# Factors of a pairwise-product layer from gathered rows in memory instead of from selection matmuls, with all seven weight chunks in three passes

## The edit

The selection matmuls, the three bf16 parts and the vector transposes go. GpSimd gathers 36 fields of a step with nine indirect DMAs of 128 rows, and the other three fields for four steps at once with three more: 39 gathers per 128 elements. The sync queue writes them field by field to a scratch of rows in device memory (three DMAs a step, one of which repeats the first 24 fields behind a row of zeros), and ten DMAs a step read them back: `first`, each field on three partitions, and `z`, seven chunks of 120 rows of 2 KB, where row 3f+k of chunk c holds field f+7k+c. Up to three steps of `z` are kept. VectorE multiplies in place, in four pieces of one, two, two and two chunks; all seven chunks are rounded by ScalarE, subtracted by VectorE and multiplied in three fp32r passes. The transposes of x1 and their copy now stand at the head of the next step, ahead of the first rounding on ScalarE. The perceptron's blocks are spread over four steps. The new function `top_blocks_in` gives the blocks of a step; `top_layers` and `end_top` use two PSUM banks of their own in turn.

```diff
--- before.py
+++ after.py
@@ -24,28 +24,36 @@
...
-QUADS = 4
-SLOTS = 10
 GROUP = 4
 GROUPS = STEPS // GROUP
...
+MAIN, EXTRA = 36, 3
+SLOTS = MAIN * STEP // P
+GATHERS = EXTRA + GROUP * SLOTS
+EMBS = 6
 NM = NF + 1
...
-PRODUCTS = NF * (NF + 1) // 2
-CHUNKS = -(-PRODUCTS // P)
-SMALL_AT = 2
-SMALL = PRODUCTS - (CHUNKS - 1) * P
-FULL = [c for c in range(CHUNKS) if c != SMALL_AT]
-SPLIT = (0, 1, 3, 4)
...
-AHEAD = 3
-RING = 7
-EMBS = 3
+AGAIN_P = 96
+ROWS = NM + AGAIN_P * SLOTS // STEP
+SCRATCH = 4
+BANDS = 3
+CHUNKS = 7
+K = NM * BANDS
+PIECES = ((0,), (1, 2), (3, 4), (5, 6))
+SPLIT = 4
+SPLIT_CHUNKS = sum(len(p) for p in PIECES[:SPLIT])
+NP = len(PIECES)
+ZS = 3
+SHARES = ((0, 32), (32, 40))
...
-        rest = sb("rest", [P, D, SLOTS])
-        parts = sb("parts", [P, D, 32], BF16)
-        x3 = sb("x3", [P, 2, COLS], BF16)
-        first = sb("first", [P, 2, COLS])
-        products = sb("products", [P, RING, COLS])
-        high = sb("high", [P, len(SPLIT), COLS], F32R)
-        low = sb("low", [P, len(SPLIT), COLS], F32R)
-        small = sb("small", [P, 2, COLS], F32R)
+        extra = sb("extra", [P, 2, EXTRA, D])
+        first = sb("first", [P, ZS, COLS])
+        z = sb("z", [P, ZS, CHUNKS, COLS])
+        high = sb("high", [P, SPLIT_CHUNKS, COLS], F32R)
+        low = sb("low", [P, SPLIT_CHUNKS, COLS], F32R)
...
-            sp.dma_start(idx[:, 0:1 + GROUP, :], ids[:, 0:1 + GROUP, :]).then_inc(ids_loaded[0], 16)
-            sp.dma_start(select_f[:, :, :], select_d).then_inc(consts_loaded, 16)
+            def write(s):
+                at = s % SCRATCH
+                main = emb[:, s % EMBS, :, :].rearrange("p j d -> p (j d)")
+                sp.wait_ge(gathered[s % EMBS], 16 * SLOTS * (s // EMBS + 1))
+                sp.dma_start(x_d[at, 0:MAIN, :].rearrange("f (a e) -> (f a e)", e=D).rearrange("(p e) -> p e", p=P),
+                             main).then_inc(written, 16)
+                sp.dma_start(x_d[at, NM:ROWS, :].rearrange("f e -> (f e)").rearrange("(p e) -> p e", p=AGAIN_P),
+                             main[0:AGAIN_P, :]).then_inc(written, 16)
+                g = s // GROUP
+                sp.wait_ge(extra_gathered[g % 2], 16 * EXTRA * (g // 2 + 1))
+                p = s % GROUP * STEP
+                sp.dma_start(x_d[at, MAIN:NF, :].rearrange("k (b e) -> b k e", e=D),
+                             extra[p:p + STEP, g % 2, :, :]).then_inc(written, 16)
+            def load_rows(s, out, share, band, begin, count):
+                f0, f1 = share
+                base = x_d[s % SCRATCH, f0 + begin:f0 + begin + 1, :]
+                rows = bass.AP(base.tensor, base.offset,
+                               [[COLS, f1 - f0], [band * COLS, BANDS], [1, count * COLS]])
+                sp.dma_start(out[BANDS * f0:BANDS * f1, :], rows
+                             ).then_inc(loaded[s % ZS][0 if band == 0 else piece_of(begin)], 16)
+            def piece_of(c):
+                return next(i for i, p in enumerate(PIECES) if c in p)
+            def load(s):
+                sp.wait_ge(written, 16 * WRITES * (s + 1))
+                if s == 0:
+                    sp.wait_ge(zeros_written, 16 * SCRATCH)
+                if s >= ZS:
+                    sp.wait_ge(used, NP * (s - ZS + 1))
+                    sp.wait_ge(x_turned, s - ZS + 1)
+                for share in SHARES:
+                    load_rows(s, first[:, s % ZS, :], share, 0, 0, 1)
+                for piece, chunks in enumerate(PIECES):
+                    for share in SHARES:
+                        load_rows(s, z[:, s % ZS, chunks_of(piece), :].rearrange("p c e -> p (c e)"), share, CHUNKS,
+                                  chunks[0], len(chunks))
+            sp.dma_start(idx[:, 0:2, :], ids[:, 0:2, :]).then_inc(ids_loaded[0], 16)
             sp.dma_start(eye[:, :], eye_d).then_inc(consts_loaded, 16)
+            sp.dma_start(pick[:, :], pick_d).then_inc(consts_loaded, 16)
...
+            for s in range(STEPS):
+                if s >= SCRATCH:
+                    for piece in range(NP):
+                        old = s - SCRATCH
+                        sp.wait_ge(loaded[old % ZS][piece], 16 * loads_of(piece) * (old // ZS + 1))
+                write(s)
+                load(s)
+                if s < W1_LOADS:
+                    m = slice(s * W1_FIELDS, min((s + 1) * W1_FIELDS, NF))
+                    sp.dma_start(w1_sb[:, m, :], w1.rearrange("(m n) o -> n m o", n=NO)[:, m, :]
+                                 ).then_inc(w1_loaded, 16)
...
-            for s in range(STEPS):
-                if s == 0:
-                    pool.wait_ge(ids_ready, 1)
-                    pool.wait_ge(zeroed, 1)
-                if s == GROUP:
-                    pool.wait_ge(ids_ready, 2)
-                if s >= EMBS:
-                    pool.wait_ge(rest_ready, s - EMBS + 1)
-                for j in range(SLOTS):
-                    rows = P if j < SLOTS - 1 else P - 32
+            for g in range(GROUPS):
+                pool.wait_ge(ids_ready, min(g + 1, 2))
+                if g >= 2:
+                    pool.wait_ge(written, 16 * WRITES * GROUP * (g - 1))
+                for k in range(EXTRA):
                     pool.indirect_dma_start(
-                        emb[0:rows, s % EMBS, j, :], None, tables,
-                        bass.IndirectOffsetOnAxis(ap=rows_at[0:rows, s, j:j + 1].bitcast(U32), axis=0),
-                    ).then_inc(gathered[s % EMBS], 16)
+                        extra[:, g % 2, k, :], None, tables,
+                        bass.IndirectOffsetOnAxis(ap=rows_at[:, g, k:k + 1].bitcast(U32), axis=0),
+                    ).then_inc(extra_gathered[g % 2], 16)
+                for s in range(GROUP * g, GROUP * (g + 1)):
+                    if s >= EMBS:
+                        pool.wait_ge(written, 16 * WRITES * (s - EMBS + 1))
+                    for j in range(SLOTS):
+                        at = EXTRA + s % GROUP * SLOTS + j
+                        pool.indirect_dma_start(
+                            emb[:, s % EMBS, j, :], None, tables,
+                            bass.IndirectOffsetOnAxis(ap=rows_at[:, g, at:at + 1].bitcast(U32), axis=0),
+                        ).then_inc(gathered[s % EMBS], 16)
...
-            def pick_first(s):
-                pe.wait_ge(turned, s + 1)
-                nc.tensor.matmul(work_ps[:, :], select[:, 0, :], x3[:, s % 2, :],
-                                 start=True, stop=True).then_inc(first_picked, 1)
-            def pick(s, c):
-                n = CHUNKS * s + c
-                if n >= AHEAD:
-                    pe.wait_ge(made, n - AHEAD + 1)
-                nc.tensor.matmul(z_ps[n % AHEAD][:, :], select[:, 1 + c, :], x3[:, s % 2, :],
-                                 start=True, stop=True).then_inc(picked, 1)
...
+            def layer1(s, piece):
+                out_ps = x1_ps[s % 2]
+                if piece == 0 and s >= 2:
+                    pe.wait_ge(x1t_ready, s - 1)
+                if piece < SPLIT:
+                    pe.wait_ge(split_low, SPLIT * s + piece + 1)
                 else:
-                    pe.wait_ge(made, n + 1)
-                    last = nc.tensor.matmul(x1_ps[:, :], ws_a[:, c, :], products[:, n % RING, :],
-                                            start=start, stop=stop)
+                    pe.wait_ge(made, NP * s + piece + 1)
+                for c in PIECES[piece]:
+                    start, stop = c == 0, c == CHUNKS - 1
+                    if piece < SPLIT:
+                        nc.tensor.matmul(out_ps[:, :], ws_h[0:K, c, :], high[0:K, c, :], start=start, stop=False)
+                        nc.tensor.matmul(out_ps[:, :], ws_l[0:K, c, :], high[0:K, c, :], start=False, stop=False)
+                        last = nc.tensor.matmul(out_ps[:, :], ws_h[0:K, c, :], low[0:K, c, :], start=False, stop=stop)
+                    else:
+                        last = nc.tensor.matmul(out_ps[:, :], ws_a[0:K, c, :], z[0:K, s % ZS, c, :],
+                                                start=start, stop=stop)
                 last.then_inc(used, 1)
...
             def turn_x1(s):
                 pe.wait_ge(x1_ready, s + 1)
-                pe.wait_ge(first_ready, min(s + 2, STEPS))
                 for g in range(BLOCKS):
-                    last = nc.tensor.transpose(work_ps[:, g * P:(g + 1) * P], x1[:, s % 2, g * P:(g + 1) * P],
+                    last = nc.tensor.transpose(x1_ps[s % 2][:, g * P:(g + 1) * P], x1[:, s % 2, g * P:(g + 1) * P],
                                                eye[:, :])
                 last.then_inc(x1_turned, 1)
             def turn_x(s):
-                pe.wait_ge(first_ready, s + 1)
-                if s:
-                    pe.wait_ge(prod_ready, 2 * s)
+                pe.wait_ge(made, NP * s + 1)
+                if s:
+                    pe.wait_ge(xb_ready, s)
                 for g in range(BLOCKS):
```

(217 more changed lines are left out.)

174 lines of the change are left out of this document (47 added, 127 removed).

## The computation

```python
e = jnp.stack([tbl_0[ids[:, 0]], ..., tbl_38[ids[:, 38]]], axis=1)      # 1024 x 39 x 16
X0 = Xi = e
for W in (W0, W1):                       # W0: 1521 x 128, W1: 4992 x 128
    mi = Xi.shape[1]
    z = jnp.einsum('bmd,bnd->bdmn', X0, Xi)
    z = z.reshape(z.shape[0], z.shape[1], M0 * mi)
    Xi = jnp.einsum('bdp,po->bod', z, W)
    res.append(Xi)
z = jnp.sum(jnp.concatenate(res, axis=1), axis=-1)                      # 1024 x 256
h = jnp.concatenate([z, dense_ctx], axis=1)
h = jnp.maximum(h @ W_top1 + b_top1, 0.0)
h = jnp.maximum(h @ W_top2 + b_top2, 0.0)
y = h @ W_top3
```

## Baseline

| | before |
|---|---|
| time, median of 3 | 478.46 us (478.03 to 478.63) |
| time of the profiled execution | 476.81 us, its span 475.0 us |
| TensorE matmul busy | 437.5 us (92%); 97.14 of the 100 us from 100 to 200 |
| VectorE busy | 321.1 us (68%) |
| ScalarE busy | 232.0 us (49%) |
| GpSimd busy | 307.3 us (65%); between 200 and 300 us 75.92 us in 80 gathers |
| granted TensorE clock, mean | 0.986; 0.79 from 12 to 24 us (TensorE busy 5.82 of 12), 0.86 from 36 to 60 us (17.29 of 24), 1.00 from 60 us on |
| DMA | 8.40 MB; slices of up to 269 GB/s at 9 tenths of the 16 engines busy |

### Profiler output for the unedited kernel

The page is one execution under the profiler, slowest core; times in us unless marked ns, Lnnn a source line. Parts: engine busy times, 40 slices in busy tenths (PEclk is TensorE's granted clock), DMA queues, the critical chain, the costliest instruction groups (busy, mean ns, idle before and its releaser), DMA issues. The chain is left out here.

```text
span 475.0 us, 6894 instructions
## 1 busy us (share of the span) xinstructions
PE 437.5 (92%) x2398; PEld 288.3 (61%) x2436; DVE 321.1 (68%) x522; ACT 232.0 (49%) x437; POOL 307.3 (65%) x324
## 2 busy tenths in 40 slices
PE   4477798999999999999999999999999999999997
PEld 1133444676466656666567656676566665666696
DVE  3375788778887873778787774587787775477500
ACT  1233555555645553455555554455555555455422
POOL 6777777777777777777777777777777777200000
PEclk9799799999999999999999999999999999999999
DMA  4029000000000000000000000000000000000000
GB/s 146 6 55 269 9 7 8 6 7 7 8 7 7 8 7 8 7 9 6 8 7 8 6 9 6 8 6 8 7 8 7 7 7 7 3 1 2 0 1 0
DMA packets 13852, 8.40 MB, mean 18 GB/s; under 512 B 6517, under 2 KB 11898, under 8 KB 13818
## 3 DMA queue, kind: packets, MB, share of 16 engines
q0 software_dynamic: 10240, 2.58, 6.2%
q1 hardware_dynamic: 3578, 5.39, 4.0%
HBM read 7.94 MB, written 0.00 MB: 17 GB/s over the span
## 5 line engine op out<-in xcount | busy, mean ns | idle before, releaser
L271 POOL DMA_INDIRECT emb<-in_tables,rows_at x320 | 307.1, 960 | 99.8 <-issue 97.2
L606 DVE TENSOR_TENSOR products<-z_ps,first 128x512 f32<-128x512 f32 x224 | 150.9, 686 | 23.7 <-PE z_ps L287 20.6
L621 DVE TENSOR_TENSOR low<-products,high 128x512 fp32r<-128x512 f32 x128 | 88.4, 690 | 36.2 <-ACT high L484 32.9
L484 ACT CAST high<-products 128x512 fp32r<-128x512 f32 x128 | 79.4, 621 | 27.5 <-DVE products L606 27.5
L353 PEld LDWEIGHTS l_ps<-prod,w_sb 128*128 128x128 f32 x624 | 79.8, 192 | 4.6
L353 PE MATMUL l_ps<-prod,w_sb 128*128 128x128 f32 x624 | 80.3, 275 | 0.5
L287 PE MATMUL z_ps<-x,select 128*128 128x512 bf16 x194 | 66.4, 395 | 6.6 <-DVE x L596 4.4
L301 PE MATMUL x_ps<-high,ws_h 128*128 128x512 f32 x128 | 62.7, 490 | 0.7 <-DVE low L621 0.7
L505 ACT COPY prod<-prod_ps 128x640 f32<-128x640 f32 x64 | 44.4, 694 | 38.3 <-PE prod_ps L337 38.3
L306 PE MATMUL x_ps<-products,ws_a 128*128 128x512 f32 x128 | 60.5, 594 | 0.0
L337 PE MATMUL prod_ps<-xb,x1t 64*128 64x160 f32 x512 | 52.7, 325 | 2.9 <-DVE products L606 1.1
(11 more groups left out here) (56 smaller groups left out, 387.2 us busy)
## 6 DMA issues: line engine op xcount, KB each, us to landing
emb<-in_tables,rows_at POOLq DMA_INDIRECT x320, 2.3
weights<-in_wt SPq DMA_DIRECT2D x2, 512.0 KB, 10.1
select_f<-in_select SPq DMA_DIRECT2D x1, 512.0 KB, 3.3
ws_a<-in_w0a SPq DMA_DIRECT2D x1, 448.0 KB, 4.5
ws_b<-in_w0b SPq DMA_DIRECT2D x1, 448.0 KB, 5.6
idx<-in_ids SPq DMA_DIRECT2D x1, 140.0 KB, 5.5
eye<-in_eye SPq DMA_DIRECT2D x1, 64.0 KB, 3.1
dense_sb<-in_dense SPq DMA_DIRECT2D x1, 64.0 KB, 6.3
```

What stands on the lines that cost most here:

```text
L271: pool.indirect_dma_start(emb[0:rows, s % EMBS, j, :], None, tables, bass.IndirectOffsetOnAxis(ap=rows_at[0:rows, s, j:j + 1].bitcast(U32) ...
L484: nc.scalar.copy(high[:, i % len(SPLIT), :], products[:, n % RING, :]).then_inc(split_high, 1)
L606: nc.vector.tensor_tensor(products[:, n % RING, :].rearrange("p (b d) -> p b d", d=D), z_ps[n % AHEAD][:, :].rearrange("p (d b) -> p b d", ...
L621: nc.vector.tensor_tensor(low[:, i % len(SPLIT), :], products[:, n % RING, :], high[:, i % len(SPLIT), :], ALU.subtract).then_inc(split_lo ...
```

## Expected

TensorE's queue bound the old kernel; the new step was set by the chain through ScalarE and VectorE, 13.8 us on average. 40 + 31 x 13.8 + 27 + 2 = 497 us, taken as 488, 8 in 10 between 458 and 508.

## Measured

New time over old: 1.102, so slower.

The changed kernel takes 528.03 us (median of four, 522.78 to 530.41) against 478.38 us: ratio 1.102, 95% interval 1.093 to 1.112. It is slower by about 50 us. The profiled execution has a span of 521.0 us, 46.0 us more than before.

The account below looks back on a forecast made before the run.

Parts of the forecast that it names:

- First x1 at about 40 us, a tail of 27 us: Start and end: gathers, write and read back put the first x1 at about 40 us, 8 us later; tail 27 us.
- TensorE loses some 1.8 us of work a step and would need 11.6 us on average: TensorE, each step: picks and two fp32 chunks go, three three-pass chunks come; net 1.8 us less, alone giving 11.6 us.
- The chain through ScalarE and VectorE makes a step 12.3 us, with fill (second-layer matmuls) 13.4: Each step: 3.3 us at its head, about 7.3 us of VectorE, 1.6 us for last chunks, up to 1.0 us fill.
- About 2 us more in each of the perceptron steps: Twelve steps with perceptron blocks: about 2 us more each, bringing the average step to 13.8 us.
- GpSimd needs 1.25 us a gather, 12.2 us a step, and stays under it: GpSimd, each step: gathers at 1.25 us each take 12.2 us, less than the 13.8 us average step.
- Traffic through memory was named as what could slow the gathers: Memory, each step: some 2 MB, against 269 GB/s seen at best, fits but could slow the gathers and pull time upward.
- The trip through memory counts once, at the start: Start: twelve gathers, a write and a read back before the first product, first x1 8 us later; no step term.
- The sum of 497 us was lowered to 488, since parts should overlap: Whole kernel: the terms gave 497 us; 488 us was taken because parts of the chain should overlap better than counted.
- The other side, 452 to 460 us, if the chain hides and the gathers set the pace: Rival, all steps: chain hides behind fill, gathers set 12.2 to 12.5 us a step, 452 to 460 us; faster got 0.31.

## Afterwards

### Why the prediction was wrong

The prediction was slower, 488 us, 458 to 508. It was slower, but by 50 us instead of 10.

**The main cause.** TensorE does have less to do, but its work no longer sets the steps: three loops of nearly the same length do. First, VectorE now reads both operands from SBUF, and a gather that starts under such an instruction ends only 0.8 us after it: 125 of 312 gathers took 1.50 us instead of 0.94, and GpSimd needed 14.2 us a step instead of 12.2. Second, the rows of a step are written, waited for and read back in one queue, 15.4 us around in an early step. Third, ScalarE rounds the products of a step only behind copies that wait for TensorE, so that VectorE and TensorE wait for each other: 12.9 us in a step with second-layer matmuls, 14.3 us on average with the perceptron's steps. TensorE alone needs 11.1 us in a step with second-layer matmuls. Without all three loops the kernel took 463.6 us, 0.970 of the kernel before. Freed of one alone it stayed slow: 522.4 us with instructions of one SBUF input on VectorE (as long, but leaving out products and low parts), 536.0 us with the first two of the four pieces rounded ahead of the copies, 534.2 us with reads of the rows of the step before, which need not wait for their own step's write. The copy of x1, the output of the first layer, marks the steps (us, one traced execution each):

| | steps 1 to 15 | steps 16 to 31 |
|---|---|---|
| before | 199.5 | 216.8 |
| changed | 222.3 | 228.8 |
| gathers unslowed | 225.9 | 228.6 |
| two pieces rounded ahead | 222.6 | 235.7 |
| reads not waiting for the write | 218.9 | 242.0 |
| gathers unslowed, two pieces ahead | 220.3 | 199.4 |
| all three | 188.1 | 199.1 |

In the second half the slowed gathers and ScalarE's order hide each other: either cure alone gains nothing, both together bring the steps well below those of before, and the trip through memory costs nothing. In the first half it takes all three. Put back alone into the kernel freed of all three, the slowed gathers cost 79 us (542.3 us), one piece instead of two rounded ahead 55 us (518.2 us), the wait of the reads for their write 33 us (496.6 us). These costs overlap and hold whatever a lower clock adds, so they don't sum to the 50 us.

Point by point:

- *First x1 at about 40 us, a tail of 27 us.* Right: 43.2 and 26.7 us.
- *TensorE loses some 1.8 us of work a step and would need 11.6 us on average.* The mechanism is right, the gain smaller: freed of the three loops a step with second-layer matmuls took 11.1 us, 1.4 us less than the 12.5 of before, and steps 16 to 31 took 12.4 us on average, perceptron included, against 13.6 before.
- *The chain through ScalarE and VectorE makes a step 12.3 us, with fill (second-layer matmuls) 13.4.* Right, and a little too long: 11.9 and 12.9 us where rows were there. But it was put at the head of the step. With only the first piece rounded and multiplied ahead of x1 these steps did not get shorter (532.3 us); the wait went through ScalarE's queue to the second piece. It was gone only with two pieces ahead (10.3 and 11.1 us).
- *About 2 us more in each of the perceptron steps.* Mis-sized: steps 12 to 15 took 63.6 us against 50.7 for steps 8 to 11, so 3.2 us a step and 15 us more than forecast over twelve steps. In the kernel before such steps already cost 2.6 us each (59.3 against 48.9 us).
- *GpSimd needs 1.25 us a gather, 12.2 us a step, and stays under it.* This step failed: 1.47 us a gather with the 0.30 us between two, 14.2 us a step. Alone it cost the changed kernel 5.7 us, since the chain, perceptron steps included, took as long (228.6 us for steps 16 to 31 with unslowed gathers, 14.3 us a step); it is what takes the gain away once the chain is shortened. The price was read beside a VectorE that multiplied out of PSUM. Traffic through memory was named as what could slow the gathers; but with the traffic unchanged and VectorE reading one SBUF input a gather took 0.95 us.
- *The trip through memory counts once, at the start.* This step failed too: it stood in every early step, since one queue issued the write, waited 6.2 us for it and then took 6.7 us to issue ten reads. Steps 1 to 8 took 15.0 us on average where 13.8 was assumed, 9.5 us in all.
- *The sum of 497 us was lowered to 488, since parts should overlap.* Nothing in the rows bore that out. The profiled execution took 522.8 us, 26 us more than the sum: 3.2 us at the start, 9.5 us in steps 1 to 8, 13.8 us in steps 9 to 31 (the perceptron steps were 15 us over, the others a little under), the tail as forecast. The four times of this kernel spread over 522.8 to 530.4 us, the profiled one lowest; the median is 5 us above it.
- *The other side, 452 to 460 us, if the chain hides and the gathers set the pace.* 463.6 us came only with the gathers unslowed and the reads freed of the write as well; with the chain shortened alone the kernel took 536.0 us.

The Trainium skill, "SBUF — State Buffer", section "Who interferes with whom", says that a VectorE instruction with two SBUF inputs contends with a GpSimd instruction that reads SBUF, and the later one blocks. The trace agrees: 1.96 us for the gather that started 0.07 us into such an instruction, 0.94 us under one that read PSUM. The same section infers that tensor_tensor does not stall the making of descriptors; here the measurement decides: the gathers, which also read their row numbers from SBUF, were held. Which of their accesses was held is not shown.

What stays open: how much the low clock of the starved stretches (0.74 from 36 to 100 us) added by itself was not tried. The kernels with unslowed gathers leave out products, and those with early reads use the factors of another step, so no kernel that computes the whole result was shown to be faster than before.

### What to carry over

When a change moves an operand of VectorE from PSUM to SBUF, price GpSimd's gathers anew: look for gathers that end a fixed time after the end of a VectorE instruction. Where several loops have nearly the same length, one cure alone shows nothing; free all of them, then put them back one at a time, and read the result by stretches of steps, since the loops that bind can differ from one stretch to the next. In a queue that runs in order, look at what stands behind a copy that waits for TensorE: that coupling, not the sum of busy times, set the step, and moving one item only passed the wait on.

### What the runs showed of the hardware that was not expected

- A gather of 128 rows took 0.94 us; when it started under a VectorE tensor_tensor with two SBUF inputs it ended 0.80 to 0.83 us after that instruction's end (up to 1.98 us in all). Under a tensor_reduce over a dimension of one, as long (1.21 us for 1024 columns against 1.22) and with one SBUF input, it took 0.94 or 0.95 us in all 165 cases. It took 0.94 us with the DMA engines busy for 8% of the time (before) and for 88% (first 100 us of steps without the three loops).
- The sync queue took 0.66 us to issue each of the ten reads a step, 6.7 us in all, half a step, though the data moved at only 154 to 187 GB/s.
- A write of 132 KB to memory that stood behind the reads of the step before took 6.2 us to land early in the kernel; at 206 to 208 us, with the reads before it issued 5 us earlier, the next reads followed the issue of the last write by 1.1 us. That the reads ahead of it cause the difference is not shown.
- fp32r passes of 512 columns that follow each other started 0.23 us apart (261.97, 262.21 and 262.44 us in the kernel without the three loops), 0.70 us for a chunk of three; the first chunk after other work took 0.77 to 0.81 us.
